# A graph layer and a sliced attention on one core: paired heads, fp16 slice logits, and a slice stage written out pass by pass

## The chip, the cores and the metric

The kernel runs on one of the eight cores of one Trainium2 chip. The metric is the device time of one execution in microseconds (us); three executions of the kernel before are known, and a fourth was profiled. Smaller is better.

## The reference

x has 3125 rows of 256. The first block normalises the rows, runs two rounds of a graph convolution over 53125 sorted edges (project, average over neighbours, two 256 x 256 matmuls, norm of the row), and adds the result to x. The second block, which the change touches, is this, with 8 heads of 64, 64 slices per head, and one batch:

```python
fx_mid = (x @ W_fx + b_fx)            # 8 heads x 64
x_mid = (x @ W_x + b_x)
slice_weights = softmax((x_mid @ W_slice + b_slice) / temp, axis=-1)   # [h, n, g]
slice_norm = slice_weights.sum(axis=2)
slice_token = einsum('bhnc,bhng->bhgc', fx_mid, slice_weights) / (slice_norm[..., None] + 1e-05)
q, k, v = slice_token @ W_q, slice_token @ W_k, slice_token @ W_v
attn = softmax(einsum('bhgc,bhkc->bhgk', q, k) * SCALE, axis=-1)
out_slice = einsum('bhgk,bhkc->bhgc', attn, v)
out_x = einsum('bhgc,bhng->bhnc', out_slice, slice_weights)
return out_x @ W_out + b_out          # added to x
```

The x that enters is layer-normed first.

## The kernel before

The program is one block per engine, in order, joined by semaphores. The 3125 rows are 25 tiles (T) of 125 rows (TN). It has five stages, one after the other: the projections of layer 1 with the tables for the graph; the sums of layer 1, in which the adjacency is built as a dense matrix and multiplied (L858); the sums of layer 2; the **slice stage**; the **chain** between the slices (the attention over 64 slices of 8 heads); and the **outputs** (L1099), one tile of 12 matmuls after another. The change lies in the slice stage and the chain, so only these are told.

The slice stage goes over the 25 tiles in passes. W_x and W_slice have been folded into one 256 x 512 matrix wxs early in the program. For tile t the steps are, with the line of each:

- VectorE (DVE) normalises the tile (L1692, f_xn); ScalarE (ACT) makes an fp16 high half of it (L1283, f_xh), GpSimd (POOL) the rest as an fp16 low half (L700, f_xl).
- TensorE (PE) transposes f_xn (L996, fp32), ACT copies the transposed tile out of PSUM (L1273, f_xT), PE computes the 512 logits (L1005, fp32, two matmuls, which the profile counts as four; L1006 adds the bias).
- The softmax: DVE takes the maximum of each head and subtracts it (L1699, L1702), ACT the exponential (L1277), DVE the sum and its inverse (L1707 to L1709), POOL the quotient (L706).
- ACT and POOL split the weights into fp16 halves too (L1289, L713). PE adds weights-times-rows to four PSUM banks, 12 matmuls per tile (L1013 to L1015, the "gather"), and transposes the weights for the outputs (L1021); ACT copies them out (L1293).

The order within a pass is written in each engine's block. In PE's pass p stand the transposes of tile p, the gather of tile p - 3, and the logits of tile p. DVE does the maximum, the subtraction, the normalisation of tile p + 2 and the sums, all of them of tile p but that one. Passes 0 to 3, and some at the end, are written out; the rest is a loop of four passes (Fori).

The chain starts when the last gather has ended (s_done). It turns the sums (L1049, L1052), makes the tokens per head (L1059, L1060), q, k and v (L1063, L1064, L1067), scores (L1073), the softmax over them, its transposes (L1077), attention times v (L1082), the product with W_out (L1089, L1091), and splits the result into fp16 halves (L1763, L1766, L1326). Between any two PE steps DVE or ACT copies a whole [64 x 512] or [128 x 512] result out of PSUM, and PE waits for it.

## Time and profile before

| what | value |
|---|---|
| median of 3 executions | 700.42 us (694.88 to 701.63) |
| profiled execution, its own time | 702.59 us |
| its span, first to last instruction | 701.1 us |
| mean granted TensorE clock | 0.948 |
| PE busy | 644.1 us, 92% of the span |
| DVE, ACT, POOL busy | 53%, 42%, 22% |
| slice stage, first transpose to the end of the last gather | 502.68 to 617.7 us |
| chain, to the first output matmul | 617.7 to 653.75 us |
| outputs, to the last matmul | 653.75 to 688.27 us |

PE's busy time comes from modelled ends of pipelined matmuls, so what a matmul costs in a row of them is read from one start to the next. The row for the clock counts in tenths of 2.4 GHz: 1.00 is 2.4 GHz, 0.50 is 1.2 GHz.

### The profile page before, as it was taken

What the parts mean: (1) busy time and instruction counts of PE and PEld (TensorE: products, weight loads), DVE (VectorE), ACT (ScalarE), POOL (GpSimd) and SP (SyncE); (2) the same over time, 40 slices, a digit from 0 to 9 for tenths busy, and PEclk for the clock granted to TensorE, in tenths of its full rate; (3) what the DMA queues carried; (4) which work ended last, traced back from release to release, by engine and by line L of the source; (5) the groups of instructions that cost most, each with busy time, mean ns of one, the idle gap of its engine ahead of it and who ended that gap; (6) DMA issues with size and microseconds to landing.
All of it is one profiled execution on the core that took longest, in us unless ns stands there. A gap on an engine that the chain in (4) does not pass through costs nothing.

```text
span 701.1 us, 14153 instructions
## 1 busy us (share of the span) xinstructions
PE 644.1 (92%) x3955; PEld 462.4 (66%) x3955; DVE 372.0 (53%) x1021; ACT 291.3 (42%) x640; POOL 151.6 (22%) x214
## 2 busy tenths in 40 slices
PE   3988989999999999999999999999599999966893
PEld 3776877677777777777766666666246666644793
DVE  3658957775666666675222334333477767622231
ACT  2234656776666666665221000010156666611000
POOL 3270200000111101111120111101256666610141
PEclk9789999999999999999999999999789999985697
DMA  6232343001111111111274332123511100100262
GB/s 148 78 85 85 82 56 93 21 20 34 46 45 37 33 40 44 44 38 30 58 182 128 89 88 66 51 58 88 164 42 29 30 29 22 30 1 0 72 195 71
DMA packets 40479, 44.75 MB, mean 64 GB/s; under 512 B 9026, under 2 KB 36505, under 8 KB 40373
## 3 DMA queue, kind: packets, MB, share of 16 engines
q1 hardware_dynamic: 34069, 29.71, 15.8%
q0 software_dynamic: 6368, 14.51, 8.1%
q8 instruction: 22, 0.36, 0.2%
q14 instruction: 20, 0.16, 0.1%
HBM read 27.61 MB, written 16.54 MB: 63 GB/s over the span
## 4 chain that ended last, share of the span: by engine, by line
PE 83%; DVE 4%; issue 3%; DMA 2%; SPq 2%; POOL 2%; ACT 1%; DVEq 0%; POOLq 0%; ACTq 0%
PE ps L858 38%; PE ps L1005 6%; PE ps L776 6%; PE ps L762 6%; PE ps L796 5%; PE ps L768 5%; PE ps L1099 5%; DMA work<-in_x 2%; PE ps L996 1%; PE ps L1013 1%; SPq L380 1%; PE ps L1015 1%; PE ps L1014 1%; PE ps L752 1%; PE ps L1021 1%
## 5 line engine op out<-in xcount | busy, mean ns | idle before, releaser
L858 PE MATMUL ps<-y,adj 125*125 125x512 f16 x1250 | 302.0, 379 | 1.7 <-ACT adj L1159 1.7
L858 PEld LDWEIGHTS ps<-y,adj 125*125 (+1 forms) x1250 | 160.5, 136 | 76.7 <-ACT adj L1159 1.9
L1159 ACT ACTIVATE adj<-ps 128x500 f16<-128x500 f32 (+1 forms) x156 | 117.6, 758 | 58.4 <-PE ps L796 57.6
L1560 DVE SCALAR_TENSOR_TENSOR work<-ps,rcnt,work 125x256 f32<-125x256 f32 x100 | 48.2, 482 | 88.3 <-PE ps L858 51.9
L1390 DVE TENSOR_TENSOR work<-work,low_t 128x512 f16<-128x512 f16 x157 | 65.9, 420 | 24.0 <-PE ps L796 21.9
L1189 ACT ACTIVATE ps<-work 125x256 f32<-125x256 f32 x50 | 20.2, 405 | 124.1 <-DVE work L1560 124.1
L796 PEld LDWEIGHTS ps<-work 128*128 128x128 f16 x628 | 49.4, 98 | 29.7 <-DVE work L1391 0.7
L653 POOL DMA_DIRECT2D y_scratch<-work x24 | 12.9, 537 | 247.9 <-DVE work L1358 247.9
L1391 DVE TENSOR_TENSOR work<-work,key_t 128x500 f16<-128x500 f16 x157 | 64.5, 411 | 0.0
L796 PE MATMUL ps<-work 128*128 128x125 f16 x628 | 62.3, 221 | 0.1
L776 PE MATMUL ps<-wl,work 128*125 128x256 f32 x200 | 54.8, 398 | 6.2 <-DVE y L1358 5.8
L762 PEld LDWEIGHTS ps<-work,wp 128*128 128x128 f32 x400 | 55.4, 203 | 4.0 <-ACT work L1123 0.8
L762 PE MATMUL ps<-work,wp 128*128 128x125 f32 x400 | 56.4, 287 | 0.6 <-ACT work L1123 0.6
L1005 PE MATMUL ps<-adj 128*125 128x512 f32 x100 | 51.9, 643 | 1.5 <-ACT adj L1273 1.5
L768 PE MATMUL ps<-wr,work 128*125 128x256 f32 x200 | 53.0, 389 | 0.0
L1364 DVE TENSOR_TENSOR work<-ps,bias_l 125x256 f32<-125x256 f32 x50 | 20.8, 416 | 49.2 <-PE ps L768 42.3
L776 PEld LDWEIGHTS ps<-wl,work 128*125 128x125 f32 x200 | 35.7, 193 | 13.2 <-issue 6.6
L1130 ACT ACTIVATE work<-ps,bias_p 128x125 f32<-128x125 f32 x100 | 31.0, 362 | 24.8 <-PE ps L762 24.6
L1099 PE MATMUL ps<-adj 128*125 128x256 f16 x300 | 35.8, 284 | 2.1 <-DVE adj L1766 2.1
L1099 PEld LDWEIGHTS ps<-adj 128*125 (+1 forms) x300 | 35.6, 143 | 2.9 <-DVE adj L1766 2.9
L768 PEld LDWEIGHTS ps<-wr,work 128*125 128x125 f32 x200 | 35.1, 196 | 3.2
L673 POOL DMA_DIRECT2D x_scratch<-work x25 | 13.2, 530 | 99.1 <-DVE stats L1592 95.7
(191 smaller groups left out, 767.6 us busy)
## 6 DMA issues: line engine op xcount, KB each, us to landing
work<-in_x SPq DMA_DIRECT2D x50, 112.0 KB
work<-xr_scratch SPq DMA_DIRECT2D x50, 112.0 KB
adj<-x_scratch SPq DMA_DIRECT2D x50, 112.0 KB
xr_scratch<-work POOLq DMA_DIRECT2D x25, 125.0 KB, 2.3
x_scratch<-work POOLq DMA_DIRECT2D x25, 125.0 KB, 2.2
out<-adj POOLq DMA_DIRECT2D x25, 125.0 KB, 2.3
y_scratch<-work POOLq DMA_DIRECT2D x24, 125.0 KB, 2.2
xr_scratch<-work SPq DMA_DIRECT2D x25, 112.0 KB
```

The source lines that it names most:

```text
L762: last = pe.matmul(ps[:, 5, mc * TN:(mc + 1) * TN], wp[:, kc, mc * P:(mc + 1) * P], hT[:, par, kc, :], start=(kc == 0), stop=(kc == 1))
L768: last = pe.matmul(ps[0:TN, 7, 0:C], hT[:, par, kc, :], wr[:, kc, :], start=(kc == 0), stop=(kc == 1))
L776: last = pe.matmul(ps[0:TN, 6, 0:C], xpT[:, par, kc, :], wl[:, kc, :], start=(kc == 0), stop=(kc == 1))
L796: last = pe.matmul(ps[:, bank, a * KEYS:(a + 1) * KEYS], oh_low[:, slot * 2 + a // 2, :, a % 2], oh_key[:, slot * 2 + a // 2, :, a % 2], s ...
L858: last = pe.matmul(ps[0:TN, j % AGG_BANKS[k], :], adj[0:TN, t, bass.ds(TN * n, TN)], y[0:TN, t, :], start=(t == 0), stop=(t == LAST))
L1005: pe.matmul(to, f_xT[:, j, kc, :], wxs[:, kc, :], start=(kc == 0), stop=False)
L1099: last = pe.matmul(ps[0:TN, j, 0:C], w_tr[:, a * PAIRS + k, bass.ds(TN * t, TN)], t_half[:, b, k, :], start=(a, b, k) == terms[0], stop=(a ...
L1130: last = act.activation(xpT[:, par, mc, :], ps[:, 5, mc * TN:(mc + 1) * TN], ACT.Relu, bias=bias_p[:, mc:mc + 1])
L1159: act.activation(adj[:, :, bass.ds(g * SUB * D5, SUB * D5)].rearrange("p s (q d) -> p q s d", q=SUB), ps[:, BANK[q % GC], 0:SUB * KEYS].re ...
L1390: dve.tensor_tensor(oh_low[:, pairs], iota_low.unsqueeze(1).to_broadcast(to[0]), one[0], ALU.is_equal)
L1391: dve.tensor_tensor(oh_key[:, pairs], iota_key.unsqueeze(1).to_broadcast(to[1]), one[1], ALU.is_equal).then_inc(oh_ready, 1)
L1560: last = dve.scalar_tensor_tensor(out=o, in0=ps[0:TN, j % AGG_BANKS[k], half * C:(half + 1) * C], scalar=rcnt[0:TN, bass.ds(n, 1)], in1=o, ...
```

## The change

It does four things. **Fp16 logits:** the folded matrix is stored as two fp16 halves (POOL makes them early in the program), the transposed tile is taken from the halves f_xh and f_xl instead of f_xn, and the logits are six fp16 matmuls instead of two fp32 ones. **Order:** the slice stage has no loop any more, each engine's order is shifted, and the gather stands four passes (LAG) behind the logits instead of three. The buffers get 3, 7, 3 or 4 slots. **Paired heads:** the chain works on four pairs of heads as 128 x 128 blocks; q and k are replaced by one matrix W_q W_k^T that is made during the slice stage, W_out is multiplied with v before the attention weights are known, and the softmax's inverse sum is applied in the last copies. **Split copies:** each result leaves PSUM in two halves, by ACT and DVE at the same time. POOL clears six tables for the blocks before the slice stage, and SP issues 11 loads where it issued 7.

The core of the diff (the chain's copies on ACT and DVE and the old chain are left out; the old lines stand above):

```diff
+    LAG = 4
+    X_SLOTS, HALF_SLOTS, E_SLOTS = 3, LAG + 3, 3
...
-    wxs_dram = nc.dram_tensor("wxs_scratch", (P, KC, HG), F32, kind="Internal").ap()
+    wxs_dram = nc.dram_tensor("wxs_scratch", (P, 2, KC, HG), F16, kind="Internal").ap()
...
+            row_lows(0)
+            row_lows(1)
+            for p in range(T + 3):
+                if p >= 3:
+                    weight_lows(p - 3)
+                if p + 2 < T:
+                    row_lows(p + 2)
+                if 2 <= p < T + 2:
+                    quotient(p - 2)
...
+            def turn_f(t):
+                pe.wait_ge(xl_ready, t + 1)
+                if t > 0:
                     pe.wait_ge(f_xT_ready, t)
+                for half, x_half in enumerate((f_xh, f_xl)):
+                    for kc in range(KC):
+                        last = pe.transpose(xt16[:, half * KC + kc, 0:TN], x_half[:, t % HALF_SLOTS, kc * P:(kc + 1) * P], ident16[0:TN, 0:TN])
+                last.then_inc(f_xt_done, 1)
+
+            def logits(t):
+                pe.wait_ge(f_xT_ready, t + 1)
+                if t >= 2:
...
                 for kc in range(KC):
-                    last = pe.transpose(ps[:, 5, kc * TN:(kc + 1) * TN], f_xn[:, j, kc * P:(kc + 1) * P], ident[0:TN, 0:TN])
-                last.then_inc(f_xt_done, 1)
...
-                    pe.matmul(to, f_xT[:, j, kc, :], wxs[:, kc, :], start=(kc == 0), stop=False)
+                    for a, b in ((0, 0), (0, 1), (1, 0)):
+                        pe.matmul(to, f_xT[:, t % 2, a, kc, :], wxs[:, b, kc, :], start=(kc + a + b == 0), stop=False)
                 pe.matmul(to, f_ones3, bxs, start=False, stop=True).then_inc(lg_done, 1)
...
+            turn_f(0)
+            for p in range(T + LAG):
...
+                if p == LAG:
+                    pe.wait_ge(sq_done[1], T)
+                    pe.wait_ge(mid_dve, BY_DVE["g"])
+                if p >= LAG:
+                    gather_slices(p - LAG)
+                if p < T:
+                    logits(p)
+                if p + 1 < T:
+                    turn_f(p + 1)
+
...
+            pe.wait_ge(mid_dve, BY_DVE["s0"])
+            turn_s(0, (4, 5))
+            pe.wait_ge(mid_act, BY_ACT["s1"])
+            turn_s(1, (4, 5)).then_inc(mid_pe, 1)
...
+            def tokens(k):
+                pair, to = slice(k * P, (k + 1) * P), ps[:, 2 + k // 2, k % 2 * P:(k % 2 + 1) * P]
+                for kc in range(KC):
+                    pe.matmul(to, wfx[:, kc, pair], sT[:, kc, pair], start=(kc == 0), stop=False)
+                return pe.matmul(to, bfx4[:, pair], nr4, start=False, stop=True)
...
+            pe.wait_ge(mid_dve, BY_DVE["nr4"])
+            for half, name in enumerate(("low", "high")):
+                pe.wait_ge(mid_act, BY_ACT[f"sT_{name}"])
+                pe.wait_ge(mid_dve, BY_DVE[f"sT_{name}"])
+                tokens(2 * half)
+                tokens(2 * half + 1).then_inc(mid_pe, 1)
+
+            for half, name in enumerate(("low", "high")):
+                pe.wait_ge(mid_act, BY_ACT[f"tok_{name}"])
+                pe.wait_ge(mid_dve, BY_DVE[f"tok_{name}"])
+                pe.matmul(ps[:, 4 + half, 0:P], g_two, tokT[:, 2 * half:2 * half + 2, :].rearrange("p k g -> p (k g)"),
+                          start=True, stop=True).then_inc(mid_pe, 1)
...
+            for half in range(2):
+                pe.matmul(ps[:, (7, 0)[half], 0:P], wv_two, tokT[:, 2 * half:2 * half + 2, :].rearrange("p k g -> p (k g)"),
+                          start=True, stop=True).then_inc(mid_pe, 1)
+            for half, name in enumerate(("low", "high")):
+                pe.wait_ge(mid_act, BY_ACT[f"gT_{name}"])
+                pe.wait_ge(mid_dve, BY_DVE[f"gT_{name}"])
+                for k in (2 * half, 2 * half + 1):
+                    last = pe.matmul(ps[:, 1, k * G:(k + 1) * G], g_blocks[:, k, :], tokT[:, k, :], start=True, stop=True)
+            last.then_inc(mid_pe, 1)
...
+            for half, name in enumerate(("low", "high")):
+                pe.wait_ge(mid_act, BY_ACT[f"vT_{name}"])
+                pe.wait_ge(mid_dve, BY_DVE[f"vT_{name}"])
+                for k in (2 * half, 2 * half + 1):
+                    to = ps[:, 2 + half, k % 2 * C:(k % 2 + 1) * C]
+                    last = pe.matmul(to, v_blocks[:, k, :], wo[:, k, :], start=True, stop=k > 0)
+                    if k == 0:
+                        pe.matmul(to, f_first_row, bo, start=False, stop=True)
+                last.then_inc(mid_pe, 1)
+            pe.wait_ge(mid_act, BY_ACT["a_exp"])
...
             for k in range(PAIRS):
-                last = pe.transpose(ps[0:1, 6, k * P:(k + 1) * P], s_sb[:, k, C:C + 1], ident[:, :])
+                for part in (TOP, BOTTOM):
+                    last = pe.matmul(ps[part, 6, k * G:(k + 1) * G], a_e[part, k, :], ident[part, part], start=True, stop=True)
...
+            pe.wait_ge(mid_act, BY_ACT["aT"])
+            pe.wait_ge(mid_dve, BY_DVE["aT"])
+            for k in range(PAIRS):
+                pe.matmul(ps[:, k, 0:C], a_blocks[:, k, :], vw[:, k, :], start=True, stop=True).then_inc(mid_pe, 1)
...
+                act.activation(f_xT[:, t % 2].rearrange("p h k n -> p (h k) n"), xt16[:, 0:2 * KC, 0:TN], ACT.Copy).then_inc(f_xT_ready, 1)
...
+            for p in range(T + LAG - 1):
+                if p < T:
+                    f_turned(p)
+                if 3 <= p < T + 3:
+                    weight_highs(p - 3)
+                if 1 <= p <= T:
+                    exps(p - 1)
+                if p + 2 < T:
+                    row_highs(p + 2)
+                if p >= LAG:
+                    w_turned(p - LAG)
...
             moments(CT * (CH - 1), T)
+            for t in range(X_SLOTS):
+                normed(t)
             inverses(CT * (CH - 1), T, 2)
-
-            def tile(t, j, ch):
-                softmax(t, j, isinstance(t, int) and t < R)
-                if not isinstance(t, int) or t + 2 < T:
-                    normed(t + 2, (j + 2) % R, isinstance(t, int) and t + 2 < R, ch + 1 + (j + 2) // R)
-                sums(t, j)
-
-            for t in range(R):
-                tile(t, t, 0)
-            with dve.Fori(1, CH - 1) as i:
-                c.loop(i - 1, 3 * R)
-                for j in range(R):
-                    tile(R * i + j, j, i)
-            c.end(CH - 2)
-            for t in range(R * (CH - 1), T):
-                tile(t, t % R, t // R)
+            for p in range(T + 1):
+                if p < T:
+                    softmax(p)
+                if p >= 1:
+                    sums(p - 1)
+                if p + 3 < T:
+                    normed(p + 3)
...
             c.link(dve.tensor_scalar(sn_e, ps[:, 0:PAIRS, C], EPS_SLICE * W_SCALE, None, ALU.add))
-            c.link(dve.reciprocal(sn_inv, sn_e))
+            dve.reciprocal(sn_inv, sn_e).then_inc(mid_dve, 1)
+            dve.wait_ge(mid_dve, BY_DVE["sn"])
+            dve.tensor_scalar(s_sb[:, 0, :], ps[:, 0, 0:C], sn_inv[:, 0:1], None, ALU.mult).then_inc(mid_dve, 1)
+            dve.tensor_scalar(nr, sn_inv, -EPS_SLICE * W_SCALE, 1.0, ALU.mult, ALU.add).then_inc(mid_dve, 1)
+            dve.tensor_scalar(s_sb[:, 2, :], ps[:, 2, 0:C], sn_inv[:, 2:3], None, ALU.mult).then_inc(mid_dve, 1)
```

The order on **PE** in the slice stage before, one pass in the loop (adj is the memory region that holds all these buffers, ps is PSUM; f_xT_ready: the transposed tile has been copied; wl_ready: the low half of the weights is there; sub_ready: the logits of two passes ago have been read):

```order
L996 MATMUL ps<-ident,adj 128x125 [waits f_xT_ready,f_xn_ready]
L996 MATMUL ps<-ident,adj 128x125
L1013 MATMUL ps<-adj 128x257 [waits xl_ready,wl_ready]
L1014 MATMUL ps<-adj 128x256
L1015 MATMUL ps<-adj 128x257
...
L1015 MATMUL ps<-adj 128x257
L1021 MATMUL ps<-adj 128x125 [waits wT_ready]
L1021 MATMUL ps<-adj 128x125 x7
L1005 MATMUL ps<-adj 125x512 [waits sub_ready,f_xT_ready]
L1005 MATMUL ps<-adj 125x512
L1006 MATMUL ps<-adj 125x512
```

And after, a pass of the same kind:

```order
L1039 MATMUL ps<-adj 128x257 [waits wl_ready]
L1040 MATMUL ps<-adj 128x256
L1041 MATMUL ps<-adj 128x257
...
L1041 MATMUL ps<-adj 128x257
L1047 MATMUL ps<-adj 128x125 [waits wT_ready]
L1047 MATMUL ps<-adj 128x125 x7
L1030 MATMUL ps<-adj 125x512 [waits sub_ready,f_xT_ready]
L1030 MATMUL ps<-adj 125x512 x5
L1031 MATMUL ps<-adj 125x512
L1020 MATMUL ps<-adj 128x125 [waits f_xT_ready,xl_ready]
L1020 MATMUL ps<-adj 128x125 x3
```

The transposes of the tile (L996 before, L1020 now) have moved from the front of a pass to its end and belong to the next tile, so the copy of the transposed tile falls beside the gather (L1039 to L1041) instead of between transposes and logits; the six logits of L1030 stand where two of L1005 stood.

The order on **DVE** before, two passes outside the loop (lg_done: logits ready, exp_ready: exponentials ready, dve_steps: its own last result):

```order
L1699 TENSOR_REDUCE adj<-ps 125x8 [waits lg_done]
L1702 TENSOR_TENSOR adj<-ps,adj 125x512 [waits dve_steps]
L1692 TENSOR_SCALAR adj<-adj,work 125x256 [waits f_xt_done,xl_ready,f_loaded0]
L1707 TENSOR_REDUCE adj<-adj 125x8 [waits exp_ready]
L1708 TENSOR_SCALAR adj<-adj 125x8 [waits dve_steps]
L1709 RECIPROCAL adj<-adj 125x8 [waits dve_steps]
L1699 TENSOR_REDUCE adj<-ps 125x8 [waits lg_done]
L1702 TENSOR_TENSOR adj<-ps,adj 125x512 [waits dve_steps]
```

And after:

```order
L1760 TENSOR_REDUCE adj<-ps 125x8 [waits lg_done]
L1763 TENSOR_TENSOR adj<-ps,adj 125x512 [waits fw_ready,dve_steps]
L1768 TENSOR_REDUCE adj<-adj 125x8 [waits exp_ready]
L1769 TENSOR_SCALAR adj<-adj 125x8 [waits dve_steps]
L1770 RECIPROCAL adj<-adj 125x8 [waits dve_steps]
L1752 TENSOR_SCALAR adj<-adj,work 125x256 [waits xl_ready,f_loaded0]
L1760 TENSOR_REDUCE adj<-ps 125x8 [waits lg_done]
L1763 TENSOR_TENSOR adj<-ps,adj 125x512 [waits fw_ready,dve_steps]
```

The sums (L1768 to L1770) are those of the tile one pass earlier, the exponential of which has been asked for a pass ago, and the normalisation (L1752) stands last.

## Rows read from the trace of the kernel before

**Rows 1.** Windows: slice start, ten passes, chain in two parts. Columns as headed.
```profile
core 0: us, PE busy (x) PEld busy (x) DVE busy (x) ACT busy (x) POOL busy (x), PEclk, DMA share, GB/s
502.68:516.35 13.67, 12.20 (x21) 4.18 (x21) 7.39 (x21) 5.22 (x11) 4.04 (x5) 0.64 0.46 111
...
541.85:584.35 42.50, 42.50 (x271) 26.13 (x271) 29.46 (x60) 27.84 (x50) 27.83 (x31) 1.00 0.10 31
...
617.73:625.40 7.67, 4.49 (x44) 3.41 (x41) 3.28 (x8) 1.61 (x2) 0.00 (x0) 0.99 0.01 2
625.40:653.75 28.35, 20.01 (x103) 12.38 (x102) 7.63 (x12) 2.41 (x4) 0.00 (x0) 0.50 0.00 0
```
**Rows 2.** Timeline of PE, one pass: start, us, line, shapes.
```profile
541.85 0.43 PE L996 MATMUL ps<-ident,adj 125*128 125x125 f32 x2
542.12 0.27 PE L1013 MATMUL ps<-adj 125*128 125x257 f16 x1
...
543.44 0.60 PE L1021 MATMUL ps<-adj 125*128 125x125 f16 x8
543.88 1.94 PE L1005 MATMUL ps<-adj 128*125 128x512 f32 x4
545.75 0.42 PE L1006 MATMUL ps<-adj 3*125 3x512 bf16 x1
546.10 0.33 PE L996 MATMUL ps<-ident,adj 125*128 125x125 f32 x1
```
**Rows 3.** Chain of waits, sums of layer 2: start, us, line, count.
```profile
439.91 56.13 PE ps L858 x260
```
**Rows 4.** Groups by form, ten passes: count, busy us, mean ns, idle before.
```profile
L706 POOL TENSOR_TENSOR adj<-adj 125x512 f32<-125x512 f32 x11 | 11.5, 1041 | 5.4 <-DVE adj L1709 5.4
L713 POOL TENSOR_TENSOR adj<-adj 125x512 f16<-125x512 f32 x10 | 11.4, 1139 | 0.0
...
L1293 ACT ACTIVATE adj<-ps 128x1000 f16 x10 | 10.1, 1011 | 0.6
...
L700 POOL TENSOR_TENSOR adj<-adj 125x256 f16<-125x256 f32 x10 | 6.4, 637 | 9.7 <-ACT adj L1283 9.7
...
L1289 ACT ACTIVATE adj<-adj 125x512 f16<-125x512 f32 x10 | 6.2, 621 | 0.0
...
L1283 ACT ACTIVATE adj<-adj 125x257 f16<-125x257 f32 x10 | 4.1, 412 | 0.0
```
**Rows 5.** Line L1692: ns of one, shortest, median, longest.
```profile
L1692 DVE TENSOR_SCALAR adj<-adj,work x25: 414/582/760, 502.1 to 602.8; 125x256 f32<-125x256 f32 x25
```
**Rows 6.** Timeline, start of the slice stage.
```profile
502.12 0.79 DVE L1692 TENSOR_SCALAR adj<-adj,work 125x256 f32<-125x256 f32 x2 [2.91 <-DMA adj<-x_scratch]
...
503.86 3.77 PE L1005 MATMUL ps<-adj 128*125 128x512 f32 x4 [0.53 <-ACT adj L1273]
...
514.08 1.98 PE L1005 MATMUL ps<-adj 128*125 128x512 f32 x4 [0.47 <-ACT adj L1273]
```
**Rows 7.** Timeline, end of the slice stage: last maximum, first step of the chain.
```profile
609.96 0.69 DVE L1699 TENSOR_REDUCE adj<-ps 125x8 f32<-125x512 f32 x1 [1.00 <-PE ps L1006]
...
617.73 0.16 DVE L1735 TENSOR_SCALAR adj<-ps 128x4 f32<-128x4 f32 x1 [4.53 <-PE ps L1015]
```
**Rows 8.** Chain of waits through the chain: start, us, line, count.
```profile
619.95 1.06 PE ps L1049 x8
...
624.15 0.38 PE ps L1059 x4
...
632.32 1.71 PE ps L1064 x2
...
635.73 1.72 PE ps L1073 x16
...
640.52 0.69 DVE adj L1754
```
**Rows 9.** Timeline of POOL, early in the program.
```profile
78.62 0.56 POOL L566 DMA_DIRECT2D cnt_scratch<-adj  x1 [27.66 <-DVE adj L1474]
```

More of the change, by code:

```diff
@@ L1016, in gather_slices @@
                 last.then_inc(s_done, 1)
-                if not first:
+                if t > 0:
                     pe.wait_ge(wT_ready, t)
@@ L1094, in outputs @@
+            for k in range(PAIRS):
+                pe.matmul(ps[:, k, 0:C], a_blocks[:, k, :], vw[:, k, :], start=True, stop=True).then_inc(mid_pe, 1)
             def outputs(t, j):
@@ new lines, in _ @@
+            for half, name in enumerate(("low", "high")):
+                act.wait_ge(mid_pe, BY_PE[f"tok_{name}"])
+                act.activation(tokT[TOP, 2 * half:2 * half + 2, :], ps[TOP, 2 + half, 0:2 * P].rearrange("p (k g) -> p k g", g=P)[:, :, 0:G],
+                               ACT.Copy).then_inc(mid_act, 1)
+            act.wait_ge(mid_clear, 6)
+            top_blocks("gT", (4, 5), g_blocks)
+            top_blocks("vT", (7, 0), v_blocks)
+            act.wait_ge(mid_dve, BY_DVE["a_sub"])
@@ L1329, in _ @@
+            act.wait_ge(mid_dve, BY_DVE["a_r"])
+            for k in range(PAIRS):
+                act.wait_ge(mid_pe, BY_PE[f"t{k}"])
+                act.activation(t_half[:, 0, k, :], ps[:, k, 0:C], ACT.Copy, scale=a_r[:, k:k + 1]).then_inc(mid_act, 1)
         @block.vector
```

427 lines of the change are left out of this document (195 added, 232 removed).

## The prediction, made before the changed kernel was run

> **What bounds the kernel now.** I read the table of the profile by stages first, then windows over the slice stage and the chain, then one pass of each engine, and at last the chain of waits where it leaves PE. The reader is to see three things.
>
> In the passes of the slice stage PE is never idle: 42.50 of 42.50 us in ten passes, at a granted clock of 1.00, while DVE is busy 29.46, ACT 27.84 and POOL 27.83 us [rows 1]. A pass takes 4.25 us (546.10 - 541.85), and its parts are read from start to start [rows 2]: the tile's transposes 0.27, the gather 1.32, the weights' transposes 0.44, the logits 1.87, the bias 0.35. So here only what shortens PE's list is worth time, until a next limit is met.
>
> At the start of the stage the clock is 0.64 [rows 1]: the first logits take 3.77 us and those of the third pass 1.98 [rows 6]. PE had waited for the first tile, which DVE got at 502.12, and its first gather comes after three passes, at 516.35.
>
> In the chain, 617.73 to 653.75, 36.0 us, PE and the copies take turns, and the granted clock is 0.99 only up to 625.40 and 0.50 after it [rows 1]. So there every PE step after 625.4 costs double, and a copy of 512 elements costs another 0.69 us [rows 8].
>
> **The slice stage, pass by pass.** Gather and weights' transposes stay: 1.32 + 0.44. Six fp16 matmuls of 512 columns take the place of 1.87 us; a row of 260 such matmuls with fp16 weights took 56.13 us, 0.216 each [rows 3], so 1.30. The bias stays at 0.35. Four fp16 transposes at the price of the weights' transposes, 0.44 / 8 = 0.055 [rows 2], make 0.22. The sum is **3.63 us for a pass of PE**, 0.62 less.
>
> The others must keep up. ACT: the copy of the transposed tile grows from 250 to 500 elements and takes then what 512 take, 0.62 (L1289), so with the exponential, which is as wide, the row halves 0.41 and the weights' copy 1.01 [rows 4] it is 0.62 x 3 + 0.41 + 1.01 = 3.28. DVE: 29.46 / 10 = 2.95 busy, about 3.1 with the waits for its own results. POOL: 1.04 + 1.14 + 0.64 = 2.82. None reaches 3.63. There is one loop over two engines: ACT's high half of the weights (0.62) releases POOL's low half (1.14), behind which stand the rows' low half (0.64) and the next quotient (1.04), which releases ACT's next high half; with about 0.05 us at each of two hand-overs that is 3.5 us per pass [rows 4]. It lies 0.1 below PE, so it is what is late next. The other new waits have a pass or more of slack: the transposed tile is asked for at the end of the pass before, and its copy lies beside 1.76 us of gather and transposes; the three slots of f_xn and f_e are freed one and two passes ahead. SP's four more loads stand ahead of the load of the fifth tile; that tile is used only after the softmax of the second, some 10 us after the first was there [rows 6], so they would have to cost over 2 us each to show.
>
> Start: the first transposes now wait for both halves, 0.41 + 0.64 us more [rows 4], and for a longer copy, so the first logits start at about 505.0 instead of 503.86; six fp16 matmuls at half clock take 2.6 instead of 3.77, so they end at 508.3 either way. Then come passes without a gather, each made of turning, copy and logits, 2.7 us warm and 4.3 cold: pass 3 ends at 518.3 (508.3 + 4.3 + 2 x 2.7 and a turn). The first gather needs the low weights of tile 0: maximum and subtraction of tile 1 stand ahead of its sums on DVE now, then quotient, high and low half; I get 519.3. From there 21 passes x 3.63 = 76.2 to 595.5; the last logits end at 595.3.
>
> End: before, 7.8 us lay between the last logits and the chain (609.96 to 617.73) [rows 7]. Now the sums of the tile before stand between the last subtraction and the last sums, and POOL takes the last quotient behind another low half: subtraction ends at +1.5, the sums of tile 23 at +2.6, its quotient 3.6, high 4.3, low 5.4, the last quotient 6.4, high 7.1, low 8.2, gather 9.9. So the chain starts at 605.2, **12.5 us earlier**. Fewest and most for this term: a pass of 3.50 (the bias at 0.22, as the fp16 matmuls) gives 15.2; a pass of 4.25, PE's present one, gives nothing in the passes and about 0.5 less than now.
>
> **The chain.** Times count from the last gather. Half rows cost about 0.42 instead of 0.69. Inverse 0.42, first scaling 0.42, transposes of two pairs 4 x 0.13 (L1049) [rows 8], copies and the small row: tokens can start at 2.3. A pair is two fp32 matmuls of 128 columns and a bias, 0.7 us at full clock (L1059: 0.38 for two of 64), so 2.8 for four pairs: 5.1. From here I take the half clock: before it fell 7.7 us after the last gather [rows 1], and this time PE pauses between the last gathers already. At half clock an fp32 matmul of 512 columns costs 1.71 (L1064, which the profile counts as two), so 0.43 for 128 and 0.86 for 256 columns; one of 64 costs 1.72 / 8 = 0.215 [rows 8]. Copies, g and v for two halves, copies, four scores: 8.1. Maximum, subtraction and exponential, 1.25 together, lie beside v times W_out, which stands first on PE: 5 matmuls of 256, 4.3: 12.4. Eight transposes 1.7 and a copy: 14.6. Four products 3.4 and the last two copies: **19.1 us, 16.9 less than 36.0**. The chain at full clock throughout would be 13.9, at half clock from its start 22.5; I stay between, nearer the slow end, because 28.35 of the present 36.0 us ran at 0.50.
>
> **The rest.** Two 1024-wide steps on POOL to split the folded matrix, some 4 us at twice L706 [rows 4], stand before the store of the counts, ahead of which POOL idled 27.66 us [rows 9]; without that cover they would delay the tables by 4. The six clears run while the first tiles are loaded. The outputs are unchanged, and so is their cold start.
>
> Sum: 12.5 + 16.9 = 29.4. Against the profiled execution's own 702.6 that is 673.2; the median of the runs shown lies 2.2 lower, so **671 us**.
>
> **Rivals.** (a) *POOL and DVE in each other's way.* Normalising 256 elements takes 0.414 to 0.760 us beside a busy POOL [rows 5], so something already makes it wait up to 0.35. If it waited a whole POOL step (1.04), DVE's pass would be 3.1 + 1.0 = 4.1, and the stage 21 x 0.47 = 10 us longer: 681. For it: POOL will be busy 2.82 of 3.63 us instead of 2.82 of 4.25, and the ACT-POOL loop has 0.1 us of slack. Against it: it has 66% already, and the longest wait was a third of a step. The Trainium skill, SBUF — State Buffer, "SBUF: two separate sides", says that VectorE and GpSimd share a port pair that one of them holds for a whole instruction while the other is fully blocked; by that rule this rival is the likelier, by the row's 0.35 it isn't. Chance 0.20.
>
> (b) *The chain stays warm.* Its PE steps come closer together, so the clock may stay near 0.99 as it did for 7.7 us: 13.9 instead of 19.1, so 666. Against it: PE still stands still for every copy, 0.3 to 0.45 us each by my sum, as it did when the clock fell. Chance 0.12.
>
> (c) *Slower: PE's clock does not come back in the slice stage.* The passes without a gather leave PE waiting for ACT between 1.6 us stretches, and at 1.2 GHz a pass would take 7.3. The clock came back during the third pass before [rows 6] with gaps of the same kind; if it stayed low in all 21 passes the stage would be 76 us longer, 747. It is slower than now from 8 such passes on (29.4 / 3.63). Against it: at half clock PE would have no gap at all in a pass, as in the passes of now. Chance 0.03.
>
> (d) *The passes don't get shorter,* because the engines walk in step at 4.25: only the chain pays, about 684. Chance 0.03.
>
> The forecast has 0.59, and 0.03 is left for what I have not seen.
>
> **How the numbers follow.** The likeliest case alone spans 664 to 678 (3.50 to 3.75 a pass, 17 to 22 us of chain). With (a) and (b) and their bounds the range is 659 to 685: a warm chain with a 3.50 pass gives 663, and the outputs' first matmuls may then be warm too, some 3 us; a 4.1 pass with a chain of 22.5 gives 684. Faster by over 1%: 0.94 (the forecast, a, b and d); within 1%: 0.03, the unseen; slower: 0.03 (c). One per cent is about the spread of the three runs, and no less can be told apart.
>
> **What would show it.** PE from one tile's transposes to the next in 3.6 us, with no idle before the gather; if a wait for POOL's low half stands there, (a) or the loop holds. The first gather near 519, the last near 604. From the first step of DVE after it to the first output matmul about 19 us, with the clock row falling from 1.0 to 0.5 inside. The prediction is wrong if a pass takes over 4 us, if the clock row is under 0.9 in the passes, or if the chain takes over 23 us.

## The result, and the profile after

The changed kernel takes **671.22 us** (median of four executions, 667.94 to 673.44) where the kernel before takes 701.02 (four, 694.88 to 702.45): a ratio of 0.959, 95% interval 0.951 to 0.966. The forecast was 671, its range 659 to 685. The total came out, but not from the terms of the sum: the slice stage gave less than forecast, the chain and the outputs more.

The profiled execution took 673.44 us, its span is 671.6, its mean granted clock 0.975 (0.948 before). Both executions are cut at the same four points: the end of the sums of layer 2 (SP's first load of the slice stage, at 496.05 before and 496.70 after), the first step of the chain, the first output matmul, and the last step of DVE.

| stage | before, us | after, us | gain | forecast |
|---|---|---|---|---|
| sums of layer 2 to the chain | 121.7 | 114.5 | 7.2 | 12.5 |
| chain | 36.0 | 15.9 | 20.1 | 16.9 |
| outputs | 47.3 | 44.5 | 2.8 | 0 |
| all before that | 496.05 | 496.70 | -0.65 | 0 |
| sum | | | 29.5 | 29.4 |

The -0.65 says nothing of the change: the end of the sums of layer 2 lies anywhere between 493.1 and 498.7 us in the traces of these runs.

Windows of the changed kernel, columns as in [rows 1]: wait for the first tile, fill, the passes, the drain from the last logits to the chain, the chain, the outputs.

```profile
core 0: us, PE busy (x) PEld busy (x) DVE busy (x) ACT busy (x) POOL busy (x), PEclk, DMA share, GB/s
496.70:506.58 9.88, 0.58 (x5) 0.35 (x5) 6.77 (x17) 2.29 (x8) 6.78 (x18) 0.71 0.72 229
506.58:521.67 15.09, 12.59 (x50) 5.87 (x51) 8.40 (x20) 7.21 (x13) 4.30 (x6) 0.74 0.31 86
524.00:596.00 72.00, 71.90 (x592) 50.69 (x590) 55.67 (x113) 54.85 (x96) 53.26 (x57) 1.00 0.11 30
600.82:611.18 10.36, 7.32 (x77) 6.24 (x77) 3.98 (x8) 5.43 (x7) 6.21 (x6) 1.00 0.00 0
611.18:627.08 15.90, 13.22 (x92) 9.92 (x89) 8.11 (x24) 7.13 (x18) 0.00 (x0) 1.00 0.01 2
627.08:660.00 32.92, 32.92 (x300) 32.72 (x300) 10.20 (x24) 0.00 (x0) 12.38 (x24) 1.00 0.59 170
```

In the passes PE is still the bound (71.90 of 72.00 us). The clock, which [rows 1] showed at 0.50 in most of the chain, is at 1.00 from the passes to the last output matmul; only the fill is still slow (0.74). One pass on PE, to be laid beside [rows 2]:

```profile
546.15 1.46 PE L1030 MATMUL ps<-adj 128*125 128x512 f16 x6
547.54 0.42 PE L1031 MATMUL ps<-adj 3*125 3x512 bf16 x1
547.90 0.39 PE L1020 MATMUL ps<-adj 125*128 125x125 f16 x4
548.13 0.27 PE L1039 MATMUL ps<-adj 125*128 125x257 f16 x1
...
549.44 0.60 PE L1047 MATMUL ps<-adj 125*128 125x125 f16 x8
549.88 0.38 PE L1030 MATMUL ps<-adj 128*125 128x512 f16 x1
```

From start to start: logits 1.39, bias 0.36, tile transposes 0.23, gather 1.31, weights' transposes 0.44, in all 3.73; most passes take 3.73 to 3.75. In six of the 20 passes from the fifth logits (523.42) to the last (599.07) the gather also waits for POOL's low half of the weights, and they take 3.82 to 4.04. So the mean of the 20 is 3.78; the forecast had 3.63.

### The profile page after: what moved, and what is told of

Its sections match the earlier page's. It is cut to its first block, busy times and chain, and to the rows that moved or that the text cites. A ratio compares the mean times of both kernels' runs of the same rounds, so it can differ in the third digit from the quotient of the medians.

```text
span 671.6 us, 13946 instructions
## 1 busy us (share of the span) xinstructions
PE 618.5 (92%) x4006; PEld 455.4 (68%) x4006; DVE 372.4 (55%) x1028; ACT 298.8 (44%) x652; POOL 158.2 (24%) x223
## 4 chain that ended last, share of the span: by engine, by line
PE 74%; POOL 9%; issue 6%; DVE 4%; DMA 2%; SPq 2%; ACT 1%; POOLq 0%; DVEq 0%; ACTq 0%
PE ps L881 40%; PE ps L799 6%; PE ps L785 6%; PE ps L791 6%; PE ps L819 5%; PE ps L1145 5%; POOL adj L735 4%; POOL adj L742 3%; DMA work<-in_x 2%; POOL adj L727 2%; PE ps L775 1%; SPq L398 1%; PE ps L1030 1%; PE ps L835 1%; DVE work L1621 0%
## 5 line engine op out<-in xcount | busy, mean ns | idle before, releaser
L1451 DVE TENSOR_TENSOR work<-work,low_t 128x512 f16<-128x512 f16 x157 | 66.0, 420 | 23.9 <-PE ps L819 21.9
L1030 PE MATMUL ps<-adj 128*125 128x512 f16 x150 | 39.4, 401 | 2.2 <-ACT adj L1318 2.2
L1145 PE MATMUL ps<-adj 128*125 128x256 f16 x300 | 33.0, 273 | 1.1 <-DVE adj L1835 1.1
L1145 PEld LDWEIGHTS ps<-adj 128*125 (+1 forms) x300 | 32.7, 136 | 1.5 <-DVE adj L1835 1.5
```

The lines of the kernel that those rows point to most:

```text
L1030: pe.matmul(to, f_xT[:, t % 2, a, kc, :], wxs[:, b, kc, :], start=(kc + a + b == 0), stop=False)
L1145: last = pe.matmul(ps[0:TN, j, 0:C], w_tr[:, a * PAIRS + k, bass.ds(TN * t, TN)], t_half[:, b, k, :], start=(a, b, k) == terms[0], stop=(a ...
L1451: dve.tensor_tensor(oh_low[:, pairs], iota_low.unsqueeze(1).to_broadcast(to[0]), one[0], ALU.is_equal)
```

## The experiments

Executions of one kernel differ by 1% and more (694.88 to 702.45 us for the kernel before), so the runs that were executed only once are read by stages of their traces; times of the whole are compared only where they were taken side by side. In the table, times count from the end of the sums of layer 2, and the pass is the mean of 20, from one start of logits to the next.

| kernel | time, us | first gather | pass | chain starts | chain |
|---|---|---|---|---|---|
| before | 702.59 | 20.6 | 4.25 | 121.7 | 36.0 |
| changed | 673.44 | 25.0 | 3.78 | 114.5 | 15.9 |
| changed, once more | 670.44 | 23.2 | 3.78 | 112.3 | 15.9 |
| fp32 logits | 678.5 | 23.9 | 4.25 | 123.3 | 15.9 |
| gather three behind | 747.3 | 23.1 | 6.99 | 189.3 | 16.0 |
| clears later | 672.3 | 24.3 | 3.78 | 113.4 | 15.9 |
| bias in fp16 | 670.4 | 23.1 | 3.78 | 112.2 | 15.9 |
| bias of 128 rows | 670.9 | 22.9 | 3.74 | 111.5 | 15.9 |
| bias of 128 rows, rows' low half later | 669.7 | 24.0 | 3.60 | 109.9 | 15.9 |
| warm start | 666.5 | 21.4 | 3.78 | 110.5 | 15.9 |
| five edits together (last of the experiments) | 662.49 | 21.4 | 3.49 | 104.9 | 15.9 |
| pauses in the chain | 677.9 | 22.9 | 3.78 | 113.3 | 23.0 |
| before, fillers in the chain | 699.3 | 19.1 | 4.25 | 120.2 | 34.2 |
| before, fillers in and ahead of the chain | 691.9 | 20.5 | 4.25 | 121.6 | 28.1 |

### What made the passes shorter

**Fp32 logits in the new order.** The two fp32 matmuls, the fp32 transposes and the smaller copy of the kernel before are put back, all else is as changed.

```diff
-                    for a, b in ((0, 0), (0, 1), (1, 0)):
-                        pe.matmul(to, f_xT[:, t % 2, a, kc, :], wxs[:, b, kc, :], start=(kc + a + b == 0), stop=False)
+                    pe.matmul(to, f_xT[:, t % 2, kc, :], wxs[:, kc, :], start=(kc == 0), stop=False)
```

> The logits are the two fp32 matmuls of the kernel before, from an fp32 transposed tile, in the new order and with everything else new. Theory: the order gives the passes nothing, the fp16 logits give all: PE's pass is 1.32 + 0.44 + 1.87 + 0.35 + 0.27 = 4.25 again, or 4.3 with the unhidden load, the last gather ends 11 to 12 us later and the end is near 683. Rival: the order itself takes waits out, so that a pass is under 4.1 and the end under 679. The chain stays at 15.9 us and at full clock if its clock hangs on its own waits alone.

From the fifth logits on the pass is 4.25 again, to 0.01 us in every one. Timeline of PE, one pass:

```profile
548.46 1.93 PE L1026 MATMUL ps<-adj 128*125 128x512 f32 x4
550.32 0.42 PE L1027 MATMUL ps<-adj 3*125 3x512 bf16 x1
550.68 0.43 PE L1017 MATMUL ps<-ident,adj 125*128 125x125 f32 x2
...
552.26 0.60 PE L1043 MATMUL ps<-adj 125*128 125x125 f16 x8
```

The chain then starts 123.3 us after the sums of layer 2, later than in the kernel before (121.7). So of the stage's gain the order by itself gave nothing; fp16 logits gave all of it, 8.9 to 11.0 against the two profiles of the changed kernel. The end, 678.5, is where the rival had it (under 679) and not where the theory did (683), but the passes, which part the two, are the theory's. Fp16 logits in the old order were not run.

**The gather three passes behind** (LAG = 3, and the loop bounds of ACT that go with it).

> The gather stands three passes behind the logits instead of four; nothing else is changed. Theory: there is a loop through all engines. After a gather come weights' transposes and logits (3.5 us), maximum and subtraction (1.45), the sums of the tile before (1.15), its quotient (1.04), high half (0.74), low half (1.16) and with it a gather two tiles later: some 9.4 us with hand-overs, for two passes, 4.7 us a pass; with four behind it is the same 9.4 us for three passes, 3.1, below PE's own 3.74. So a pass of about 4.7, PE waiting for POOL's low half in every one, the stage 20 us longer, the end near 691. Rival (the distance only fills the pipeline and the passes are PE's alone): 3.74 to 3.8, and the first gather one pass earlier.

It took 747.3 us, worse than either. Timeline of one pass, with the waits in brackets:

```profile
561.16 0.28 PE L1039 MATMUL ps<-adj 125*128 125x257 f16 x1 [2.43 <-POOL adj L742]
...
562.93 1.46 PE L1030 MATMUL ps<-adj 128*125 128x512 f16 x6
...
564.68 0.39 PE L1020 MATMUL ps<-adj 125*128 125x125 f16 x4
...
565.11 0.59 ACT L1318 ACTIVATE adj<-ps 128x500 f16<-128x500 f16 x1 [0.97 <-PE ps L1020]
...
565.59 0.62 ACT L1334 ACTIVATE adj<-adj 125x512 f16<-125x512 f32 x1
...
566.29 1.15 POOL L742 TENSOR_TENSOR adj<-adj 125x512 f16<-125x512 f32 x1 [2.42 <-ACT adj L1334]
...
567.50 0.28 PE L1039 MATMUL ps<-adj 125*128 125x257 f16 x1 [2.43 <-POOL adj L742]
```

From gather to gather are 6.34 us, PE idle for 2.43 of them; other passes took up to 9.1. My loop of 4.7 was the wrong one: on ACT the high half of the weights (L1334) stands behind the copy of the turned tile (L1318), which PE turns only at the end of the pass before. With the gather in that same pass the loop closes in one pass: gather and transposes 1.77, logits and bias 1.75, turn and copy 0.91, high half 0.70, low half 1.21. Four behind takes the gather out of that loop. The distance is no gain over the old order; it is what lets this order run at all. PE's idle also cost clock: 0.89 over 530 to 650.

**The bias: type or rows.** In the pass shown with the result, the weight load of the bias starts with its matmul (547.54), not ahead of it, and so does the next one (547.89); the load of the gather's second matmul (L1040, which starts at 548.24) starts 0.11 ahead. Timeline of PE's loads in the changed kernel:

```profile
547.54 0.13 PEld L1031 LDWEIGHTS ps<-adj 3*125 3x125 bf16 x1 [0.39 <-issue]
547.89 0.23 PEld L1020 LDWEIGHTS ps<-adj 125*128 125x128 f16 x4 [0.23 <-issue]
548.07 0.10 PEld L1039 LDWEIGHTS ps<-adj 125*128 125x128 f16 x1
548.13 0.10 PEld L1040 LDWEIGHTS ps<-adj 125*128 125x128 f16 x1
```

Two kernels ask why: one gives bias and ones in fp16, the other gives them 128 rows, 125 of the bias zero.

```diff
-        bxs = r.take([3, HG], BF16)
-        f_ones3 = r.take([3, TN], BF16)
+        bxs = r.take([P, HG], BF16)
+        f_ones3 = r.take([P, TN], BF16)
```

> The bias of the logits and its row of ones are fp16 instead of bf16; still three rows. Theory A (the weight load of a tile of 3 rows is not hidden behind the matmul before, nor the next load of 125 rows behind it): no change, a pass stays at 3.74 and the loads of L1031 and L1020 still start with their matmuls. Theory B (PE pays for the switch between fp16 and bf16): a pass falls by 0.14 to 0.28 us, so to 3.46 to 3.60 on PE, or to the 3.5 of the loop between ACT and POOL, and the last gather ends 3 to 5 us earlier.

> The bias and its ones have 128 rows instead of 3, of which 125 of the bias are zero; still bf16. POOL clears the bias ahead of its load (some 0.5 us at the start of the stage). Theory A (a weight load of another number of rows than the matmul before cannot be hidden): a pass falls by 0.14 to 0.28 us, to 3.46 to 3.60 on PE or to the 3.5 of the loop between ACT and POOL, and the last gather ends 3 to 5 us earlier. Theory B (the type): no change, 3.74.

Fp16 changes nothing: 3.74 in the plain passes, and the loads at the same places. With 128 rows the load goes ahead: the logits take 1.30 instead of 1.39, the bias 0.22 instead of 0.36, and PE's part of a pass 3.49 to 3.53. So it is the rows. The mean pass however is 3.74: they go 4.05, 3.52, 3.73 in turn. What comes ahead of a long one, all engines, without the gather (this pass takes 3.73, the next, from 562.66, 4.05):

```profile
558.93 1.46 PE L1032 MATMUL ps<-adj 128*125 128x512 f16 x6
...
559.48 1.16 POOL L744 TENSOR_TENSOR adj<-adj 125x512 f16<-125x512 f32 x1 [0.74 <-ACT adj L1336]
559.49 1.29 DVE L1754 TENSOR_SCALAR adj<-adj,work 125x256 f32<-125x256 f32 x1
...
560.23 0.38 PE L1033 MATMUL ps<-adj 128*125 128x512 bf16 x1
...
560.82 0.42 ACT L1330 ACTIVATE adj<-adj 125x257 f16<-125x257 f32 x1 [0.90 <-DVE adj L1754]
...
561.32 0.67 POOL L729 TENSOR_TENSOR adj<-adj 125x256 f16<-125x256 f32 x1 [0.68 <-ACT adj L1330]
...
561.95 1.04 POOL L737 TENSOR_TENSOR adj<-adj 125x512 f32<-125x512 f32 x1
```

POOL's low half of the weights (L744) starts 0.01 us ahead of DVE's normalisation (L1754), which then takes 1.29 instead of 0.38. ACT's high half of the rows waits 0.90 for it, POOL's low half of the rows 0.68 for that, and the quotient behind it is late; so the low half that the next gather waits for starts 4.25 us after this one. In the passes without the collision POOL's loop takes 3.53, the 3.5 of the forecast. This is rival (a)'s mechanism: it was there in the changed kernel too (seven normalisations of 19 delayed ACT, by up to 0.9 us, and six gathers waited for what came after), but PE's 3.74 hid most of it.

**The rows' low half in POOL's idle time**, with the bias of 128 rows.

```diff
                     weight_lows(p - 3)
-                if p + 2 < T:
-                    row_lows(p + 2)
                 if 2 <= p < T + 2:
                     quotient(p - 2)
+                if p + 2 < T:
+                    row_lows(p + 2)
```

> Two edits together: the bias of 128 rows again, and on POOL the low half of the rows stands behind the quotient instead of ahead of it, so that POOL does it while ACT makes the high half of the weights. Theory: with the bias of 128 rows PE needs 3.52 us a pass, and what held the passes at 3.74 then was the loop of ACT and POOL (low half 1.15, rows 0.67, quotient 1.04, then 0.7 idle for ACT's high half: 3.53 to 3.57), which every third pass was made 4.05 by DVE's normalisation standing still behind POOL's low half (1.29 instead of 0.38 us) and so delaying the rows. With the rows in the idle 0.7 us the loop is 2.9 to 3.0, collisions are absorbed, and every pass is 3.52: over 20 passes 70.5 us instead of 75.7, the end 5 us earlier than the changed kernel. Rival (the collisions themselves set the pass, wherever the rows stand): some passes of 3.9 to 4.1 remain and the mean stays at 3.7 or more.

Between the two: passes of 3.50, 3.62 and 3.72, mean 3.60, and no 4.05. POOL waits no longer for the rows, but ACT does, and the copy of the turned weights stands behind that wait:

```profile
548.91 1.26 DVE L1754 TENSOR_SCALAR adj<-adj,work 125x256 f32<-125x256 f32 x1
...
550.20 0.42 ACT L1330 ACTIVATE adj<-adj 125x257 f16<-125x257 f32 x1 [0.90 <-DVE adj L1754]
...
550.53 0.99 ACT L1340 ACTIVATE adj<-ps 128x1000 f16<-128x1000 f16 x1
...
551.57 0.44 PEld L1049 LDWEIGHTS ps<-adj 125*128 125x128 f16 x8 [0.27 <-ACT adj L1340]
```

### The fill

**The clears** were put behind the first two low halves of the rows.

> The six clears of POOL stand behind the first two low halves of the rows instead of ahead of the first tile. Theory (a memset holds the port that DVE needs): the 125x5 operation of DVE that took 2.41 us takes 0.17 again, DVE normalises the first tile at about 502.8 (when its load has landed, so only 0.65 us earlier, counted from the end of the sums of layer 2), and the first logits, the first gather and the end come some 0.7 us earlier; nothing changes in the passes (3.78 us). Rival (the 2.41 us are a wait of DVE for something else, such as its own chain): the operation stays at 2.4 us and nothing moves. If the clears then meet DVE's normalisation of the third tile, that one is stretched instead, at no cost.

Timeline of DVE and POOL, changed kernel, then this one:

```profile
500.50 2.41 DVE L1711 TENSOR_SCALAR work<-work 125x5 f32<-125x5 f32 x1
500.67 2.20 POOL L719 MEMSET adj<- 4x512 f32 x6
```

```profile
500.53 0.17 DVE L1711 TENSOR_SCALAR work<-work 125x5 f32<-125x5 f32 x1
```

The 125x5 operation of DVE takes 0.17 again, and the first logits start 9.3 us after the sums instead of 9.8 to 9.9. The clears, which I had priced at nothing, cost half a microsecond by holding up DVE, not through POOL's time. Whether the end came earlier can't be read: the first gather (24.3) and the chain (113.4) lie between those of the two profiles of the changed kernel.

**A warm start.** 36 matmuls into an unused bank on PE, ahead of the first turned tile.

```diff
+            for _ in range(36):
+                pe.matmul(ps[0:TN, 5, :], y[0:TN, 0, 0:TN], y[0:TN, 0, :], start=True, stop=True)
             pe.wait_ge(slice_w_in, 32)
             turn_f(0)
```

> 36 matmuls of 512 columns into a bank that nobody reads stand on PE between the sums of layer 2 and the first turned tile, some 8 us at full clock, in a wait of 9 us. Theory (the fill is late because PE starts at half clock): the first logits take 1.4 us instead of 2.82, those of the second tile too, and the first gather starts at 517 to 518 instead of 521.7, the end 4 us earlier. Rival (the fill is bound by the latency through DVE, ACT and POOL, not by PE): the first logits are shorter, but the first gather comes less than 1.5 us earlier. Second rival: the clock falls again in the waits of the first passes, and the gain is 1 to 2 us.

The clock is 1.00 in the whole fill, the first logits take 1.43 us instead of 2.75, and the first gather comes 21.4 us after the sums, against 23.2 and 25.0 in the two profiles of the changed kernel. So the half clock costs the fill 1.8 to 3.6 us; which of the two is chance, as the second profile of the same kernel shows:

```profile
505.68:519.07 13.39, 10.88 (x50) 5.28 (x51) 8.41 (x20) 7.21 (x13) 4.31 (x6) 0.87 0.34 96
```

There the clock rose after the first tile (mean 0.87), in the first profile after the second (0.74).

### The chain and the clock

**Pauses in the changed chain:** DVE does extra work ahead of its first step and ahead of the small row.

> DVE does two extra sums (0.7 us each) ahead of the first step of the chain and two ahead of the small row that the tokens wait for, so that PE stands still for about 1.4 us more at two places, as it did in the kernel before. Theory (the clock falls where PE waits that long between its steps): the granted clock falls to 0.50 within the tokens, the PE steps behind them cost double, and the chain is 26 to 29 us; the first outputs are at half clock again, so the end is 13 to 16 us later. Rival (the chain is short enough at any rate, and waits of that size change nothing): the chain is 15.9 + 2.9 = 18.8 us at 1.00, the end 2.9 us later.

```diff
+            for j in range(2):
+                dve.tensor_reduce(f_sm[:, j, :], f_e[:, j, :].rearrange("p (h g) -> p h g", h=H), AX_X, ALU.add)
             c.link(dve.tensor_scalar(sn_e, ps[:, 0:PAIRS, C], EPS_SLICE * W_SCALE, None, ALU.add))
```

Windows, columns as before:

```profile
609.50:613.81 4.31, 2.90 (x20) 2.31 (x20) 2.51 (x6) 1.94 (x4) 0.00 (x0) 1.00 0.01 4
613.81:627.46 13.65, 13.65 (x51) 10.20 (x52) 3.66 (x11) 2.64 (x8) 0.00 (x0) 0.50 0.00 0
627.46:631.52 4.06, 2.33 (x20) 1.67 (x16) 2.34 (x6) 2.09 (x5) 0.00 (x0) 1.00 0.01 2
```

PE waited 1.82 us at the first place and 1.34 at the second. The clock fell to 0.50 at 613.8 and came back at 627.5, and PE was busy all of that time. The chain took 23.0 us from its first step: 7.1 more, of which 1.4 is the second pause; the other 5.7 I put down to the clock. So pauses of that size inside the chain are enough to make this one cold for a while. The outputs were warm. Both theories missed: the clock does fall, but not for good.

**What cooled the kernel before.** PE's long waits up to the fall of the clock at 625.2 were one ahead of the last gather and two inside the chain:

```profile
616.21 0.28 PE L1013 MATMUL ps<-adj 125*128 125x257 f16 x1 [2.31 <-POOL adj L713]
...
619.95 1.06 PE L1049 MATMUL ps<-ident,adj 128*128 128x128 f32 x8 [1.81 <-DVE adj L1738]
...
622.82 0.45 PE L1059 MATMUL ps<-adj 128*64 128x64 f32 x4 [1.37 <-DVE adj L1742]
```

Two kernels put fillers into waits of PE, first in the chain only, then also in the one wait before the last gather. The edit that the second has beyond the first:

```diff
+                if last_:
+                    for _ in range(10):
+                        pe.matmul(ps[:, 5, :], f_wh[:, 2, 0:P], f_wh[:, 2, :], start=True, stop=True)
                 pe.wait_ge(wl_ready, t + 1)
                 pe.wait_ge(xl_ready, t + 1)
```

> The kernel before, with fp16 matmuls of 512 columns into unused banks put on PE in eight of the waits of its chain (8, 6, 5, 2, 16, 3, 3 and 8 of them, 0.22 us each at full clock). Theory (about half of the gain in the chain is the clock): the granted clock stays at 1.00, the 20.0 us of PE work that ran at half clock take 10, and the chain falls from 36.0 to about 26 us; the outputs start warm, another 2.8 us; so the kernel before would be 12 to 13 us faster, near 688. The rest, 26 against 15.9, is then what pairs and split copies give. Rival (the clock falls all the same, or its cost is hidden by the copies): the chain stays above 33 us.

> As the kernel before with its fillers in the chain, and ten more fp16 matmuls on PE in its wait for the last low half of the weights, which took 2.32 us ahead of the last gather. Theory (the clock falls some 9 to 12 us after a wait of that kind, not in the wait, so what made the chain cold was the wait in front of it): the clock stays at 1.00 from the last logits to the outputs, and the chain takes 27.8 us: 25.7 as the parts that ran at full clock show (10.2 to the end of the tokens, 8.6 from the turned weights on, in between 6.9 of q, k, v, scores and their copies) and some 2 for the fillers; at most 28.5 against 36.0 before. So the clock is worth 8 us of the chain and the rest of the gain, some 12, is pairs and split copies. Rival (something else, such as the fp32 matmuls themselves, brings the clock down): it falls again near the end of the tokens and the chain stays at 33 to 36 us.

With fillers in the chain only, PE is busy 11.77 of 11.84 us from the last gather on, and the clock still falls, in the middle of busy work, and is back at 642.9. The chain takes 34.2 us, as the rival had it, and the whole 699.30 beside 700.74 for the kernel before:

```profile
617.37:629.21 11.84, 11.77 (x96) 8.12 (x97) 3.43 (x9) 1.61 (x2) 0.00 (x0) 1.00 0.00 1
629.21:642.86 13.65, 13.65 (x52) 6.32 (x51) 4.01 (x7) 1.81 (x3) 0.00 (x0) 0.50 0.00 0
```

With the wait before the last gather filled too, it never falls, and the chain takes 28.1:

```profile
616.06:645.68 29.62, 28.89 (x209) 16.48 (x210) 10.91 (x20) 4.02 (x6) 0.00 (x0) 1.00 0.00 1
645.68:660.00 14.32, 14.32 (x131) 14.32 (x132) 4.25 (x10) 0.00 (x0) 4.81 (x9) 1.00 0.46 145
```

The whole took 691.87 beside 701.93 for the kernel before. So of the chain's 20.1 us the clock is at least 7.9 (36.0 - 28.1, since the fillers take time too), and at most 12.2 are pairs, split copies and a shorter list, which were not run apart. The outputs, whose code is that of the kernel before, took 44.6 instead of 47.3: their 2.8 are the clock as well.

With the chain filled, then, the one wait ahead of the last gather decided whether the clock fell. That it alone cooled the kernel before is not shown: no run fills that wait and leaves the chain's waits of 1.81 and 1.37, and the run with pauses fell with waits of 1.82 and 1.34. The changed kernel has neither. With the gather four behind, four gathers are left when the logits end where there were three, and the wait of 2.31 has become three of 0.73, 1.35 and 0.96; inside its chain the longest is 0.72. The longest of the three:

```profile
606.76 0.28 PE L1039 MATMUL ps<-adj 125*128 125x257 f16 x1 [1.35 <-POOL adj L742]
```

The clock was at 1.00 in the whole chain in nine profiles with this chain, but not always ahead of it, and not in the tenth. With fp32 logits a wait of 1.87 us ended at 611.50 and the clock was at 0.50 from 611.78 to 615.20, before the chain. With the gather three behind, a wait of 2.84 ended at 682.36, ahead of the last gather, and the first 1.2 us of the chain were at 0.50:

```profile
684.89:686.08 1.19, 0.95 (x9) 0.72 (x8) 1.12 (x5) 0.78 (x2) 0.00 (x0) 0.50 0.00 0
686.08:700.85 14.77, 12.73 (x84) 9.58 (x84) 6.98 (x20) 6.35 (x17) 0.00 (x0) 1.00 0.01 2
```

So a long wait ahead of the last gather can bring the clock down but doesn't by itself keep a chain cold: this one took 16.0 us. Why the clock stayed low so much longer in the kernel before is open.

### Everything together

One kernel has the bias of 128 rows, the rows' low half later, the clears later, 34 fillers at the start, and on ACT the copy of the turned weights ahead of the rows' high half; the changed kernel ran beside it.

```diff
+                if p >= LAG:
+                    w_turned(p - LAG)
                 if p + 2 < T:
                     row_highs(p + 2)
-                if p >= LAG:
-                    w_turned(p - LAG)
```

> What the runs so far point to, together: the bias of 128 rows; on POOL the low half of the rows behind the quotient; on ACT the copy of the turned weights ahead of the high half of the rows (in the run with the two edits before, PE waited 0.27 us for that copy where ACT stood behind a stretched normalisation); the six clears behind the first low halves; and 34 filler matmuls on PE between the sums of layer 2 and the first tile. Theory (each was a wait of its own): passes of 3.52 to 3.60 us (mean of 20), the first gather some 19.5 to 21.5 us after the end of the sums of layer 2 where the changed kernel had 23 to 25, the chain still 15.9 at full clock; median near 661 us, 10 less than the changed kernel. Rival (the collisions of DVE and POOL only move): passes of 3.7, and the gain is that of the warm start alone, 665 to 667.

> The changed kernel once more, unaltered, beside the run above on the same chip: 671 us, within the 668 to 673.5 that its first four executions spanned. What varies between executions is expected at the start of the slice stage: the first gather comes 22.9 to 25 us after the end of the sums of layer 2, by how many of the first tiles PE still runs at half clock, while passes (3.74 to 4.04) and chain (15.9) are the same to 0.1 us.

From the fifth on the passes are all of 3.49 or 3.50 us, PE without a gap. No normalisation of these passes stands behind POOL any more (0.38 each); a 125x8 operation of DVE takes 0.55 instead of 0.17, which delays nothing on PE. Windows of the passes and the chain:

```profile
525.00:588.00 63.00, 63.00 (x563) 49.72 (x562) 54.19 (x109) 54.87 (x90) 51.69 (x54) 1.00 0.12 36
600.09:615.98 15.89, 13.21 (x92) 9.91 (x89) 8.10 (x24) 7.14 (x18) 0.00 (x0) 1.00 0.00 2
```

Median 665.26 us (six executions, 662.49 to 666.58; ratio to the kernel before 0.951, interval 0.947 to 0.954); the changed kernel beside it 670.12 (six, 668.61 to 675.01, one of them above the 673.5 expected; 0.958, 0.954 to 0.963). No execution of the one overlaps the other, so it beats both kernels, the changed one by 0.7%. The gain is 4.9 where I expected 10: the time fell where the rival had it (665 to 667), but with passes and a fill as short as the theory's. The profiled execution was 8.0 below that of the changed kernel beside it, 7.4 of it in the slice stage; the other five, of which no trace was kept, took 664.8 to 666.6 at a mean clock of 0.978 to 0.982 against 0.984. Where they lost clock is open. In the fill the late clears cost some back: SP's loads wait for them, and DVE's fifth normalisation waited 0.81 us for its tile.

## What held of the prediction, step by step

- **PE bounds the passes: right. A pass of 3.63: too short**, 3.78. The term that was mis-sized is the logits: 1.39 instead of 1.30, as the load of the three-row bias behind them does not go ahead. The bias (0.36 for 0.35) and the tile's transposes (0.23 for 0.22) were as forecast. The other 0.04 of the mean are the six gathers that waited for POOL's low half. With 128 rows the logits take 1.30 and the bias 0.22, and the pass is 3.49: my lower bound, which had the bias at 0.22. Over 21 passes the difference cost 3.2 us.
- **The ACT-POOL loop of 3.5: right**, 3.53 where PE got out of its way.
- **The fill.** I had the first gather 23.25 us after the sums; it came after 25.0 and 23.2. The step held in one execution and missed by 1.7 in the other, by chance of the clock. That the clears cost nothing was wrong by 0.5. (516.35, which I gave for the first gather of the kernel before, is the start of the transposes ahead of it; the gather starts at 516.62. The sum does not use it.)
- **The drain:** 10.4 against 9.9. Passes, fill and drain (3.2, 1.7 and 0.5) make up the 5.3 us that the stage lacks.
- **The chain: the wrong step is the clock**, "from here I take the half clock". It stayed at 1.00, rival (b), to which I gave 0.12. My argument against (b) was that PE would stand still 0.3 to 0.45 us per copy "as it did when the clock fell". That misread the kernel before, whose waits ahead of the fall were 2.31 in front of the last gather and 1.81 and 1.37 in the chain. The other argument, the pauses between the new drain's gathers, did not hold either: each was shorter (1.35 at most). The rest of the sum was near: 13.9 forecast for a warm chain, 15.9 measured; where the 2.0 lie is open. The sign that I had named, the clock row falling from 1.0 to 0.5 inside the chain, did not show.
- **The outputs: 0 forecast, 2.8 measured**, for the same reason: they start warm now. It stood only in the low bound.
- **The total is luck.** Of the forecast 29.4 us, the stage gave 5.3 too little and the start of the program 0.65, the chain 3.2 and the outputs 2.8 too much, and these cancel. The span of the likeliest case was given as 664 to 678; its two terms (3.50 to 3.75 a pass, 17 to 22 us of chain) give only 666 to 676.
- **Rival (a)** was put as a pass of 4.1. Its wait exists: a 125x5 operation of DVE took 2.41 us beside six clears, and normalisations up to 1.37 beside a low half, instead of 0.17 and 0.38. The Trainium skill, SBUF — State Buffer, "SBUF: two separate sides", says that one of VectorE and GpSimd holds the shared ports for a whole instruction while the other is fully blocked, where VectorE's instruction is of a kind that needs them. The trace agrees with that, and [rows 5] (0.35 at most) understated it. The sign that I had named, a wait for POOL's low half before the gather, stands in six passes of 20. The price did not follow, since a pass has slack at that place: the mean moved by 0.04 us, until PE got faster. Rivals (c) and (d) did not occur.

## What to carry to other kernels

When a chain of small steps runs at half clock, read the engine's waits in front of it as well as those inside: here both kinds brought the clock down, and the chain was warm in the runs in which both were short or filled. Price each step on PE with its neighbours: here a matmul of three rows between full ones left its own weight load and the next one's uncovered, and 125 zero rows were cheaper. A written-out order has a smallest distance that it needs; count it through each engine's queue, with every instruction that stands ahead of the one that is waited for.

## What the runs showed of the hardware that was not expected

- The granted clock fell while PE was busy almost without a gap: at 629.2 us in the run with fillers in the chain only, whose last long wait (2.32 us) had ended at 617.4, and at 613.8 in the run with pauses, whose waits of 1.82 and 1.34 had ended at 609.6 and 612.1. In both it came back by itself, after 13.65 us in which PE was busy throughout. With fp32 logits it fell 0.3 us after the end of a wait of 1.87 and was back 3.4 us later. What sets the delay and the length is open, as is which of the two lengthened waits brought it down in the run with pauses.
- A weight load of 3 rows behind a matmul of 128 rows, and one of 125 rows behind that, do not go ahead of their matmuls; loads of 125 or 128 rows behind 125 or 128 do. The two cost 0.22 us a pass (3.74 against 3.52). The Trainium skill, TensorE: Matmul & The Clock Gate, "Part 3: Packing small matmuls — row/col tiling", says that a load overlaps matmuls in flight only when the row group differs; it also has loads into the background weight buffer pulled ahead. As far as shapes tell, the trace shows the first the other way round: loads of full height overlapped matmuls of full height in every pass, and the load of another height did not. Here the measurement decides; which buffer a load went to, no run shows.
- Six memsets of POOL in a row held DVE for all of their 2.20 us, not for one of them: a 125x5 operation that started 0.17 us ahead of them took 2.41 us instead of 0.17.
